# Two edits in a chain of stages: bank and order changes in the latents stage, transfer and split order at the perceiver's end

## The diff under test

In the latents stage the values' products go to banks 3 and 4 instead of 6 and 7, which the keys use. A batch's fourth read-out is issued after the first two chunks of transposes of the batch before, and no longer ahead of all four. At the perceiver's end the store of pair 61 is issued ahead of the loads for the next stage, and the split of the output weights begins at step 508 instead of 512.

```diff
--- before.py
+++ after.py
@@ -1377,7 +1377,7 @@
         v_items = [(k, h) for k in range(KT) for h in range(2)]
         v_of = lambda b: v_items[b * len(v_items) // B:(b + 1) * len(v_items) // B]
         place = {"x2": lambda b, t: (b * NT + t) % 3, "zT": lambda b, c: 3 + (b * C + c) % 3, "cT": lambda c: 3 + c % 3,
-                 "cT last": lambda: 4, "K": lambda q, h: 6 + h, "V": lambda k, h: 6 + h}
+                 "cT last": lambda: 4, "K": lambda q, h: 6 + h, "V": lambda k, h: 3 + h}
         reader = {"x2": dve_s, "zT": act_s, "cT": act_s, "cT last": act_s, "K": dve_s, "V": dve_s}
         bank_of, users = {}, [None] * 8
 
@@ -1469,16 +1469,16 @@
 
         @block.tensor
         def _(pe):
-            def read_out(b):
+            def read_out(b, tiles):
                 m = b % 2
                 pe.wait_ge(aT_in[m], 16 * (b // 2 + 1))
                 pe.wait_ge(vo_in[m], 16 * (b // 2 + 1))
-                for t in range(NT):
+                for t in tiles:
                     ps = claim(pe, "x2", b, t)
                     pe.matmul(ps[:, :], aT[m][:, t * P:(t + 1) * P], vo[m][:, :], start=True, stop=True).then_inc(*pe_s.mark("x2", b, t))
 
-            def transposed(b):
-                for c in range(C):
+            def transposed(b, chunks):
+                for c in chunks:
                     ps = claim(pe, "zT", b, c)
                     for t in range(NT):
                         if c == 0:
@@ -1519,12 +1519,15 @@
             pe.wait_ge(setup, 4)
             pe.wait_ge(ones_row, 2)
             pe.wait_ge(small, 16 * len(smalls))
-            read_out(0)
+            read_out(0, range(NT))
             context()
             for b in range(B):
                 if batch(b + 1):
-                    read_out(b + 1)
-                transposed(b)
+                    read_out(b + 1, range(NT - 1))
+                transposed(b, range(2))
+                if batch(b + 1):
+                    read_out(b + 1, range(NT - 1, NT))
+                transposed(b, range(2, C))
                 keys(b)
                 for k, h in v_of(b):
                     values(k, h)
@@ -1716,6 +1719,7 @@
         z_in, o_out, blank = sem("z_in"), sem("o_out"), sem("blank")
         wout_in, o_ahead = sem("wout_in"), sem("o_ahead")
         AHEAD = 1
+        WOUT = STEPS - NT
         Wout, o_next = read_out_tiles(Wq, Wkv, T)
         wout_part = lambda n, k: Wout[n][:, 2 * k:2 * k + 2, :]
         dup = [sem(f"dup{m}") for m in range(2)]
@@ -1834,10 +1838,10 @@
                 if p % BP == BP - 1 and p + 1 < PAIRS:
                     sp.wait_ge(*pe_s.after("K", p))
                     load(p // BP + 1)
+                if p >= 2:
+                    store(p - 2)
                 if p == PAIRS - 1:
                     ahead()
-                if p >= 2:
-                    store(p - 2)
                 n0, n1 = (min(n * BLANKS, blanks.shape[0]) for n in (p, p + 1))
                 whole = n0 + (n1 - n0) // 32 * 32
                 if n0 < whole:
@@ -2056,9 +2060,9 @@
                 if t == 3:
                     probabilities(g - 1, 4)
 
-                if STEPS <= n < STEPS + 4:
+                if WOUT <= n < WOUT + 4:
                     act.wait_ge(wout_in, 16)
-                    act.activation(wout_part(0, n - STEPS), f32(wout_part(1, n - STEPS)), ACT.Copy).then_inc(*act_s.mark("hi", "Wout", n - STEPS))
+                    act.activation(wout_part(0, n - WOUT), f32(wout_part(1, n - WOUT)), ACT.Copy).then_inc(*act_s.mark("hi", "Wout", n - WOUT))
 
         @block.vector
         def _(dve):
@@ -2124,8 +2128,8 @@
                     probabilities(g - 1, 3)
                 if t == 3:
                     probabilities(g - 1, 4)
-                if STEPS + 1 <= n < STEPS + 5:
-                    x = n - STEPS - 1
+                if WOUT + 1 <= n < WOUT + 5:
+                    x = n - WOUT - 1
                     dve.wait_ge(*act_s.after("hi", "Wout", x))
                     lo(wout_part(1, x), f32(wout_part(1, x)), wout_part(0, x), "Wout", x)
 
```

## The program it belongs to

```python
x = x + _L0_xattn_ref(_layernorm(x), ctx, ctx, mask, ...)
x = x + _L0_ffn_ref(_layernorm(x), ...)          # slots; ends in alpha @ slot_values, read out through wo
x = x + _L1_xattn_ref(ctx_1024, _layernorm(x), mask_bk0, ...)   # perceiver
x = x + _L1_ffn_ref(_layernorm(x), ...)          # experts

def _L1_xattn_ref(x, latents, mask, ...):        # x: context, latents: normalized stream, 16 heads of 64
    xn = layernorm(x, ln_x_g, ln_x_b)
    ln = layernorm(latents, ln_l_g, ln_l_b)
    q = ln @ Wq
    kv = jnp.concatenate((xn, ln), axis=1) @ Wkv
    k, v = jnp.split(kv, 2, axis=-1)
    q, k, v = (heads(q) * scale, heads(k), heads(v))
    sim = where(mask_full, q @ k.T, max_neg)
    out = softmax(sim) @ v
    return layernorm(out @ Wout, ln_o_g, ln_o_b)
```

## Where the time went without the edit

| what | value |
|---|---|
| time, median of 3 | 2928.11 us (2919.59 to 2929.59) |
| profiled execution | 2921.61 us, span 2919.8 us, clock 0.953 |
| PE busy | 2646.1 us (91%) |
| VectorE (DVE) busy | 2023.6 us (69%) |
| ScalarE (ACT) busy | 1517.6 us (52%) |
| GpSimd (POOL) busy | 1522.0 us (52%) |
| DMA, whole span | mean 120 GB/s |

### One profiled run, no edit

How to read it: one execution, slowest core, us unless ns; L and a number is a source line. 1 busy time by engine, 2 the same in 40 slices (tenths; PEclk the granted TensorE clock), 3 DMA queues, 4 the chain that set the end, 5 groups by cost and what they waited for, 6 DMA issues and landing times. The chain is left out here.

```text
span 2919.8 us, 41005 instructions
## 1 busy us (share of the span) xinstructions
PE 2646.1 (91%) x14566; PEld 2188.7 (75%) x14566; DVE 2023.6 (69%) x4005; ACT 1517.6 (52%) x2897; POOL 1522.0 (52%) x1149
## 2 busy tenths in 40 slices
PE   6699999986778699999999999999999998799698
PEld 5577777763436588888888888888888887677476
DVE  3677777742546377777777777777777777577666
ACT  2234334331213277777777777777777777111175
POOL 2355544320000166666666666666666666465555
PEclk9899999998878899999999999999999999899899
DMA  5212222133348633334333343233433314668475
GB/s 188 56 54 56 56 57 57 41 96 128 139 145 312 228 74 80 106 83 115 81 77 109 80 118 81 75 111 76 122 80 77 109 51 136 210 238 288 157 275 187
DMA packets 212526, 351.15 MB, mean 120 GB/s; under 512 B 75839, under 2 KB 82370, under 8 KB 204631
## 3 DMA queue, kind: packets, MB, share of 16 engines
q1 hardware_dynamic: 193539, 284.89, 32.8%
q0 software_dynamic: 11680, 45.02, 4.2%
q10 hardware_dynamic: 7104, 18.61, 1.6%
HBM read 172.47 MB, written 156.64 MB: 113 GB/s over the span
## 5 line engine op out<-in xcount | busy, mean ns | idle before, releaser
L1880 POOL TENSOR_SCALAR pa_Pr<-pa_Pr,pa_rs 128x590 f32<-128x590 f32 x512 | 902.4, 1769 | 485.1 <-DVE pa_rs L2109 484.9
L2113 DVE TENSOR_REDUCE pa_least<-pa_S 128x1 f32<-128x590 f32 x512 | 390.7, 763 | 230.0 <-PE pa_S L1944 227.9
L2034 ACT ACTIVATE pa_Pr<-pa_S,pa_least 128x590 f32<-128x590 f32 x512 | 385.5, 753 | 99.4 <-DVE pa_least L2113 96.0
L2066 DVE TENSOR_TENSOR pa_PTl<-pa_W,pa_PTh 128x512 fp32r<-128x512 f32 (+1 forms) x640 | 421.2, 684 | 20.5 <-ACT pa_PTh L2005 16.4
L2005 ACT ACTIVATE pa_PTh<-pa_W 128x512 fp32r<-128x512 f32 (+1 forms) x640 | 367.0, 596 | 58.4 <-PE pa_W L1955 47.1
L1955 PE MATMUL pa_W<-pa_ident,pa_Pr 128*128 128x128 f32 (+1 forms) x2560 | 369.7, 275 | 0.6
L1955 PEld LDWEIGHTS pa_W<-pa_ident,pa_Pr 128*128 128x128 f32 (+1 forms) x2560 | 302.4, 142 | 30.0 <-POOL pa_Pr L1880 2.8
L1971 PE MATMUL pa_O<-pa_PTh,pa_V 128*128 128x512 f32 (+1 forms) x640 | 289.2, 452 | 18.6 <-DVE pa_PTl L2066 14.4
L1972 PE MATMUL pa_O<-pa_PTl,pa_V 128*128 128x512 f32 (+1 forms) x640 | 253.4, 396 | 0.0
L1942 PE MATMUL pa_S<-pa_U,pa_Qh 128*128 128x296 f32 (+1 forms) x1024 | 228.9, 305 | 7.5 <-ACT pa_Pr L2034 0.5
L1942 PEld LDWEIGHTS pa_S<-pa_U,pa_Qh 128*128 128x128 f32 x1024 | 183.2, 188 | 55.5 <-ACT pa_Pr L2034 21.3
(11 more groups left out here) (503 smaller groups left out, 6545.6 us busy)
## 6 DMA issues: line engine op xcount, KB each, us to landing
xs_s<-pa_Ql SPq DMA_DIRECT2D x57, 576.0 KB
pa_Um<-pa_U SPq DMA_DIRECT2D x128, 147.5 KB
pa_Qh<-pa_Qh SPq DMA_DIRECT2D x128, 128.0 KB
o_s<-pa_O_hi SPq DMA_DIRECT2D x64, 256.0 KB, 2.0
o_s<-pa_O_lo SPq DMA_DIRECT2D x64, 256.0 KB, 2.3
Wkv_hi<-o_s SPq DMA_DIRECT2D x8, 2048.0 KB, 11.3
Wkv_lo<-o_s SPq DMA_DIRECT2D x8, 2048.0 KB, 17.0
l_xa<-x SPq DMA_DIRECT2D x8, 1024.0 KB, 6.5
```

The lines of the kernel that those rows point to most:

```text
L1880: pool.tensor_scalar(p, p, rs[:, g % 2, t:t + 1], None, ALU.mult).then_inc(*pool_s.mark("probs", n))
L2034: act.activation(Pr[g % 2][:, t, :], scored[n % 2], ACT.Exp, scale=-1.0, bias=least[:, g % 2, t:t + 1], accum_out=rs[:, g % 2, t:t + 1]).t ...
L2066: dve.tensor_tensor(out, src, f32(hi_ap), ALU.subtract).then_inc(*dve_s.mark(*name))
L2113: dve.tensor_reduce(least[:, g % 2, t:t + 1], scored[n % 2], AX, ALU.min).then_inc(*dve_s.mark("least", n))
```

## Forecast, written ahead of the run

In the latents stage PE has most of the work, with the DMA engines 73% busy also a limit. Gains of 6 us there and 2 us at the perceiver's end take 2928.1 to about 2920 us, range 2908 to 2930.

## Measured

Run time stayed within half a per cent, down by 0.33%.

The changed kernel took 2916.61 us in the median of 19 runs (2905.28 to 2926.89), the kernel before, measured beside it, 2926.38 us: ratio 0.9967, 95% interval 0.9958 to 0.9977, which is 9.7 us off. Measured once more, beside the experiments, the ratio was 0.9950 (0.9931 to 0.9969). The profiled execution took 2913.24 us with a span of 2911.4 us (before: 2921.61 and 2919.8 us).

The account below looks back on a forecast made before the run.

Parts of the forecast that it names:

- two waits of PE for banks: Latents stage: fourth read-out waits for the first of three banks, 8.9 us; first values matmul for the keys' bank, 8.4 us.
- the first term: Latents stage: a gain of 6 us from PE's waits for banks.
- I count a third, 6 us: Latents stage: of PE's 17.3 us of waits, a third, 6 us, is gained; transfers and VectorE take the rest.
- The 17.3 us of PE's waits: Latents stage: PE's idle time that the change touches, 8.9 us in 5 waits and 8.4 us in 7.
- the transfers would take the rest: Latents stage: beyond the 6 us, the rest goes to transfers, same bytes in less time, and to VectorE's batch work.
- the second term: Perceiver's end: a gain of 2 us from the earlier store and earlier weight splits.
- about 5 of the 7 us: Perceiver's end: loads start 7 us later, and late weights and VectorE's splits give back about 5 us, leaving 2 us gained.
- The prediction's reading of the wait: Perceiver's end: ScalarE waits 3.02 us for a store behind 6 MB of loads; with the store first that wait goes.
- The tail: Perceiver's end: with the weight splits begun earlier, the tail loses some 4 us of splits.
- The way to the other side: Late loads stop ScalarE some 6 us, splits lengthen last steps by 5 us, latents stage stays transfer-bound: about 2935 us.

## Looking back

### Why the prediction held in its time and direction, and missed in both of its terms

The prediction gave 2920 us (2908 to 2930), a gain of 8 us: 6 us in the latents stage and 2 us at the perceiver's end. The time came out at 2916.6 us, 9.7 us faster than before (ratio 0.9967, 0.9958 to 0.9977), and in a second measurement the ratio was 0.9950 (0.9931 to 0.9969). Time and direction were right. The two terms were off in opposite ways and partly cancelled, so that the time came out near 2920 us is in part luck.

**The main cause.** All of the gain comes from the latents stage, and there from the two edits together. With the two latents edits alone the kernel took 0.9934 of the time of before (0.9913 to 0.9956); with the two edits of the perceiver's end alone 1.0007 (0.9993 to 1.0020). From the first to the last evacuation of values the stage took 117.0 and 119.2 us with the old code and 103.4 to 104.1 us with the new, 14.4 us less by the means of 118.1 and 103.7 us.

**The mechanism was right: two waits of PE for banks.** The prediction named them, and with both edits both are gone: the fourth read-out waits for the first of three banks, and the values wait for the bank that the keys have just filled. What it didn't see is that they lie on one loop and hide each other. VectorE works through a batch in a fixed order (normalize, add, statistics, low part, low part of the keys, low part of the values) and can't begin the next before the values are read. With the read-out moved alone, PE reached the values earlier and then waited 13.5 instead of 8.4 us for the keys' bank: the time per batch fell from 14.87 only to 14.43 us. With the banks separated alone, the read-out's wait stayed (10.4 us) and with it 10.7 us of VectorE's wait for the high parts: 14.57 us. With both, VectorE's own idle time fell from 3.74 to 1.06 us of a batch, and the batch took 12.1 us. In this one batch the edits save 0.4 and 0.3 us apart and 2.8 us together. Other batches before were slower, so the mean over four batches says it better: 16.0 us with the old code, 15.3 us with the read-out moved alone, 15.2 us with the banks separated alone, 12.7 us with both. Apart they save 0.7 and 0.8 us per batch, together 3.3 us. The device times don't show this for themselves: alone the two edits took 0.9984 (0.9970 to 0.9998) and 0.9967 (0.9954 to 0.9981) of the time of before, 14 us when added up, and both together 0.9934 (0.9913 to 0.9956), 16 us by the medians and 19 us by the ratio.

**The step that failed in the first term: "I count a third, 6 us."** The 17.3 us of PE's waits were no bound, and the third was a guess. Counting PE's waits misses what the late values cost VectorE, 3.40 us in one batch before and 1.06 us after. The term measured 14.4 us. Four batches at 3.3 us less are 13 us, and a fifth, with two units of values, 21.4 us in the mean before and 25.6 us with the change, took 4 us of it back; the rest of the 14.4 us lies outside these five.

**The transfers gave back a part, as forecast, but in one place.** The prediction said that the transfers would take the rest, since they must carry the same bytes in less time. They did it at a single wait: the fourth batch makes two units of values, and the second needs the buffer of a store issued just before. That wait was 4.75 us before (in part for PE's own matmuls) and 12.5 to 13.4 us with the change. With one unit of values moved to the fifth batch it disappeared, and the kernel took 0.9925 of the time of before (0.9897 to 0.9953); the stretch fell by another 5.8 us, while a wait of 4.87 us came up in front of the next batch's add. So about half of the wait was the order of that one store. The rest I put down to the load of the DMA engines, which no run tried by itself. They moved 369 GB/s from 910 to 925 us before the change and 406 GB/s with it:

```profile
910.00:925.00 15.00, 12.87 (x57) 9.75 (x55) 5.70 (x14) 5.33 (x10) 1.20 (x2) 0.95 0.94 369
```

```profile
910.00:925.00 15.00, 9.80 (x42) 6.92 (x40) 4.70 (x12) 2.71 (x6) 1.87 (x2) 0.93 1.04 406
```

The Trainium skill, DMA: Bandwidth & Descriptors, Specifications, puts the ceiling of the fabric at 435 GB/s; the 406 GB/s here lie below it.

**The step that failed in the second term: "about 5 of the 7 us" given back.** The prediction expected 2 us from the end. From the copy of the last keys to the last high part the four profiles with the old end took 40.05 to 40.20 us and the four with the new end 41.02, 41.25, 41.75 and 43.28 us: it lost 0.8 to 3.1 us. The 43.28 us hold 1.4 us that lie behind the last scaling, where TensorE's granted clock was 0.67, against 0.82 in the profile with 41.02 us. The prediction's reading of the wait was right. The load of the weights left 9.8 us after the last keys' copy where it had left 1.9 us after it, and ScalarE waited 1.59 to 1.95 us for it instead of 3.02 us for the store. The tail gave nearly what was forecast: from the end of the last scaling to the last high part it was 11.5 us and is 8.4 us, 3.1 us less where 4 were forecast. But the last scaling ended 28.7 us after the last keys' copy before and 32.6 us after it in the changed kernel, 3.9 us later although the 3.02 us wait was gone. So 6.9 us were given back where about 5 were forecast. The splits were priced as VectorE's and ScalarE's own time only. In the last steps GpSimd is at work as well, and beside the splits its operations are longer: the low part took 2.31 us instead of 1.29 us, the last scaling 2.73 and 3.25 us instead of 1.77 us. Each of the two lost 1.0 us in the changed kernel, one right behind the other, which can account for up to 2.0 us of the 6.9, the wait for the weights for 1.6; the rest wasn't taken apart. The last head's transposes wait for that scaling, 2.46 us in the changed kernel. In the tail, where the splits stood before, GpSimd had nothing to do.

**The way to the other side**, loads so late that ScalarE stops for 6 us and splits that lengthen the steps by 5 us, was the right kind of loss, but too large: ScalarE waited 1.6 to 2.0 us for the weights, and the end lost 0.8 to 3.1 us in all. And the latents stage, which that case left bound by transfers, gained 14 us.

**What stays open.** The size of the gain isn't settled closer than the intervals: the trace's 14.4 us less in the stage and 1 to 3 us more at the end would be about 12 us, and the two measured ratios leave 6.7 to 12.3 and 9.1 to 20.2 us. The two latents edits alone (0.9934) came out better than the whole change did at first (0.9967, 0.9958 to 0.9977), and these two intervals don't meet; the 1 to 3 us that the end costs in the traces are only a part of that gap of 10 us, and no run explains the rest. The second measurement, 0.9950, fits with either. Which of the two edits at the end costs the time was not tried, since they weren't run apart.

### What to carry to other kernels

When an engine waits in two places of one loop, each wait can hide behind the other: price them together by the loop's period on the engine that closes it, and try both edits before dropping either. After a loop gets shorter, look for the stores and loads that had just enough time in it; one unit of work moved to a neighbouring iteration was worth 5.8 us in the stage's trace here. Moving work out of a tail is a gain only if the engines there have no neighbour that it disturbs: ask which engine is idle in the old place and busy in the new one.

### What the runs showed of the hardware that I had not expected

A split on VectorE that reads two operands from SBUF (`Wq_lo<-Wq_lo,Wq_hi`) and a GpSimd operation that reads SBUF slow each other when they overlap. In the changed kernel VectorE's split ran from 2467.66 to 2468.88 us; GpSimd's low part, begun at 2467.70 us, took 2.31 us, 1.02 us over its 1.29 us. The next split ran from 2469.76 to 2471.09 us, and the scaling begun at 2469.99 us took 2.73 us, 0.96 us over its 1.77 us. In the other order, in the second profile of the same kernel, GpSimd's low part began at 2468.83 us and kept its 1.28 us, and VectorE's split took the time:

```profile
2468.89 2.30 DVE L2070 TENSOR_TENSOR Wq_lo<-Wq_lo,Wq_hi 128x1024 fp32r<-128x1024 f32 x1
```

In these three the one that comes second is longer by nearly the time for which the first still runs. The Trainium skill, SBUF — State Buffer, Who interferes with whom, says that a VectorE instruction with two inputs in SBUF contends with a GpSimd instruction that reads SBUF. The same section calls the shared ports an exclusive lock and says that the issue order decides who blocks. The three pairs above agree. A fourth doesn't by the profile's starts: in the second profile the last scaling began at 2471.36 us, ahead of the split, and still took 3.25 us, 1.48 us over its 1.77 us, while the split kept its usual time:

```profile
2471.77 1.21 DVE L2070 TENSOR_TENSOR Wq_lo<-Wq_lo,Wq_hi 128x1024 fp32r<-128x1024 f32 x1
```

The kernel with one unit of values moved to the fifth batch shows the same pair (scaling 3.25 us from 2455.60 us, split 1.21 us from 2456.01 us). So that such a pair costs about the overlap is shown; which of the two pays isn't always told by who starts first. The low parts of the probabilities (`pa_PTl<-pa_W,pa_PTh`), which VectorE reads from PSUM and SBUF, ran beside GpSimd's scalings without this: both the 1.28 us of two such low parts from 2466.46 us and the 1.77 us of the scaling from 2465.97 us are their usual times.

The start of the latents stage scatters, and TensorE's granted clock with it. With the same code, the time from the stage's first GpSimd instruction to its first evacuation of values was 48.7 us in one profile and 42.5 us in another, and the stage lasted 162.8 and 155.9 us. From 20 to 30 us after that first instruction the granted clock was 0.50 of full speed in the first, the lower of its two levels, and 0.75 in the second; in the next 10 us it was 0.67 and 0.83. Which of the two, the clock or the late work, came first isn't shown.
